# Expert weights of each tile: from copies by VectorE to DMAs at a register address

### What does this kernel compute?

```python
def _L1_ffn_ref(x, Wr, br, ln_g, ln_b, W1, b1, W2, b2):
    xt = x.reshape(N, D)                       # N = 16384, D = 128, hidden 512, 8 experts
    top_p, top_idx = jax.lax.top_k(jax.nn.softmax(xt @ Wr + br, axis=-1), 2)
    weights = top_p / top_p.sum(axis=-1, keepdims=True)
    xn = layernorm(xt)
    xe = xn[None, :, :] * ln_g[:, None, :] + ln_b[:, None, :]
    h = gelu(einsum('end,edh->enh', xe, W1) + b1[:, None, :])
    y = einsum('enh,ehd->end', h, W2) + b2[:, None, :]
    ...
    return (weights[:, :, None] * sel).sum(axis=1)   # sel: the token's rows of y

x = x + _L0_conv_ref(_gn(x), ...)
t = to_tokens(x)
t = t + _L1_attn_ref(_ln_t(t), ...)
t = t + _L1_ffn_ref(_ln_t(t), ...)
```

### Which lines change?

VectorE no longer copies the weights and biases of a tile. SyncE loads them, for the tile after next, from HBM at an address that it reads from the expert table: W1 with its bias (258 KB) and W2 with its bias (320 KB). W2 is read from the input; W1 is scaled and its bias computed in SBUF during the first images, and both are stored to `w1_dram`, from which the tiles load them. W2 and its bias are no longer kept in SBUF.

```diff
         psum = ctx.enter_context(nc.psum_tensor("psum", [P, 8, 512], F32))
         slots_dram = nc.dram_tensor("slots_dram", (EXPERTS * REGION + SLOTS, ROW), F32, kind="Internal").ap()
+        w1_dram = nc.dram_tensor("w1_dram", (P, EXPERTS, HIDDEN + CHUNKS), F32, kind="Internal").ap()
         y_dram = nc.dram_tensor("y_dram", (2 * TOKENS, P), F32, kind="Internal").ap()
...
         wts = sb("wts", [wwidth])
         C = {k: cst[:, a:b] for k, (a, b) in ccol.items()}
         W = {k: wts[:, a:b] for k, (a, b) in wcol.items()}
-        w1_all = sb("w1_all", [EXPERTS, HIDDEN])
-        w2_all = sb("w2_all", [EXPERTS, HIDDEN])
-        b2_all = sb("b2_all", [EXPERTS, P])
+        w1_all = sb("w1_all", [EXPERTS, HIDDEN + CHUNKS])
         t_all = sb("t_all", [IMAGES * POS])
         wt1 = sb("wt1", [IMAGES * TILES])
         wt2 = sb("wt2", [IMAGES * TILES])
...
         used[0] = 0
-        W1C = [cut(HIDDEN) for _ in range(2)]
-        W2C = [tiles(cut(HIDDEN), CHUNKS) for _ in range(2)]
-        B1C = [cut(CHUNKS) for _ in range(2)]
-        B2C = [cut(P) for _ in range(2)]
+        W1B = [cut(HIDDEN + CHUNKS) for _ in range(2)]
+        W2B = [cut(HIDDEN + P) for _ in range(2)]
+        W1C = [buf[:, 0:HIDDEN] for buf in W1B]
+        B1C = [buf[:, HIDDEN:HIDDEN + CHUNKS] for buf in W1B]
+        W2C = [tiles(buf[:, 0:HIDDEN], CHUNKS) for buf in W2B]
+        B2C = [buf[:, HIDDEN:HIDDEN + P] for buf in W2B]
         XT = [cut(SLOTS) for _ in range(2)]
         H = [tiles(cut(CHUNKS * SLOTS), CHUNKS) for _ in range(2)]
         YS = [tiles(cut(SLOTS), SUB) for _ in range(2)]
...
             for n in range(2):
                 sp.dma_start(X[n], x[n]).then_inc(x_in[n], 16)
             sp.dma_start(tids[:, :], tid).then_inc(tid_in, 16)
-            sp.dma_start(w1_all[:, :, :], w1).then_inc(ffn_in, 16)
-            sp.dma_start(w2_all[:, :, :], w2).then_inc(ffn_in, 16)
-            sp.dma_start(b2_all[:, :, :], b2).then_inc(ffn_in, 16)
+            sp.dma_start(w1_all[:, :, 0:HIDDEN], w1).then_inc(ffn_in, 16)
             sp.wait_ge(prepped, 1)
             sp.dma_start(slots_dram[EXPERTS * REGION:EXPERTS * REGION + SLOTS].rearrange("(p j) r -> p j r", p=P),
...
             sp.wait_ge(dummy_in, 16)
             sp.wait_ge(pads_in, 16 * EXPERTS)
-            def load_slots(ahead):
-                t, r, q = ahead(0)
+            sp.wait_ge(w1_stored, 16)
+
+            def load_up(t, r, q):
+                p = q % 2
+                e = sp.value_load(e_tab[0:1, ds(t, 1)], min_val=0, max_val=EXPERTS - 1)
+                if some(CHUNKS * (t - 1)):
+                    sp.wait_ge(h_psum, CHUNKS * (t - 1))
+                if some(CHUNKS * (t - 1)):
+                    sp.wait_ge(h_ready, CHUNKS * (t - 1))
+                sp.dma_start(W1B[p], w1_dram[:, ds(e, 1), :].rearrange("p o h -> p (o h)")).then_inc(w1_in[p], 16)
+
+            def load_down(t, r, q):
+                p = q % 2
+                e = sp.value_load(e_tab[0:1, ds(t, 1)], min_val=0, max_val=EXPERTS - 1)
+                if some(t - 1):
+                    sp.wait_ge(y_psum, t - 1)
+                if some(t - 1):
+                    sp.wait_ge(y_ready, t - 1)
+                sp.dma_start(W2B[p], w2b[:, ds(e, 1), :].rearrange("p o h -> p (o h)")).then_inc(w2_in[p], 16)
+
+            def load_slots(t, r, q):
                 at = sp.value_load(row_tab[0:1, ds(t, 1)], min_val=0, max_val=EXPERTS * REGION)
                 if some(16 * SUB * r):
                     sp.wait_ge(y_done[q], 16 * SUB * r)
                 sp.dma_start(XS[q][:, :, :], slots_dram[ds(at, SLOTS)].rearrange("(p j) r -> p j r", p=P)
                              ).then_inc(xs_in[q], 16)
-            tile_turns(sp, load_slots)
+            for q in range(2):
+                load_up(q, 0, q)
+                load_down(q, 0, q)
+            for q in range(RING - 1):
+                load_slots(q, 0, q)
+
+            def tile(ahead):
+                if ahead(2):
+                    load_up(*ahead(2))
+                if ahead(RING - 1):
+                    load_slots(*ahead(RING - 1))
+                if ahead(2):
+                    load_down(*ahead(2))
+
+            tile_turns(sp, tile)
             for q in range(RING):
                 sp.wait_ge(y_done[q], 16 * SUB * len(range(q, FFN_TILES, RING)))
...
             def bias(o, rows, stop=False):
                 return mm(o, onesb[0:3, :], rows[0:3, :], stop=stop)
+            def up_bias():
+                pe.wait_ge(ffn_in, 16)
+                for e in range(EXPERTS):
+                    for c in range(CHUNKS):
+                        last = mm(PSB[:, 2 * P + e * CHUNKS + c:2 * P + e * CHUNKS + c + 1],
+                                  w1_all[:, e, c * P:(c + 1) * P], W["ln_bT"][:, e:e + 1])
+                last.then_inc(lnb_psum, 1)
+
             def b_query(n, h, p):
+                if isinstance(n, int) and n == 0:
+                    up_bias()
                 pe.wait_ge(prepped, 1)
                 pe.wait_ge(ut_ready, 2 * n + 2)
                 if some(n):
...
             turns(pe, turn_body)
-            pe.wait_ge(ffn_in, 48)
-            pe.wait_ge(kvo_ready, IMAGES)
-            for e in range(EXPERTS):
-                for c in range(CHUNKS):
-                    last = mm(PSB[:, e * CHUNKS + c:e * CHUNKS + c + 1], w1_all[:, e, c * P:(c + 1) * P],
-                              W["ln_bT"][:, e:e + 1])
-            last.then_inc(lnb_psum, 1)
-
             PX, PH, PY = psum[:, 0, :], psum[:, 1:5, 0:SLOTS], [psum[:, 5, :], psum[:, 6, :]]
...
             def up(t, r, q):
                 p = q % 2
                 pe.wait_ge(xt_ready, t + 1)
-                pe.wait_ge(w1_ready, t + 1)
+                pe.wait_ge(w1_in[p], 16 * (r * (RING // 2) + q // 2 + 1))
                 for c in range(CHUNKS):
                     if some(CHUNKS * (t - 1) + c + 1):
                         pe.wait_ge(h_ready, CHUNKS * (t - 1) + c + 1)
...
             def down(t, r, q):
                 p = q % 2
                 pe.wait_ge(h_ready, CHUNKS * (t + 1))
-                pe.wait_ge(w2_ready, t + 1)
+                pe.wait_ge(w2_in[p], 16 * (r * (RING // 2) + q // 2 + 1))
                 if some(t - 1):
                     pe.wait_ge(y_ready, t - 1)
                 for j in range(SUB):
...
                     act_of(UT[:, half * 512:(half + 1) * 512], PU, ACT.Copy).then_inc(ut_ready, 1)
                 return step
+            def up_scale():
+                act.wait_ge(lnb_psum, 1)
+                for e in range(EXPERTS):
+                    last = act_of(w1_all[:, e, 0:HIDDEN], w1_all[:, e, 0:HIDDEN], ACT.Copy,
+                                  scale=W["ln_gT"][:, e:e + 1])
+                last.then_inc(w1_scaled, 1)
+                act.wait_ge(w1_scaled, 2)
+                act.dma_start(w1_dram, w1_all[:, :, :]).then_inc(w1_stored, 16)
+
             def b_query(n, h, p):
+                if isinstance(n, int) and n == 1:
+                    up_scale()
                 act.wait_ge(bq_psum, n + 1)
                 if some(n):
                     act.wait_ge(qt_psum, n)
...
             turns(act, turn_body)
-            act.wait_ge(lnb_psum, 1)
-            for e in range(EXPERTS):
-                last = act_of(w1_all[:, e, :], w1_all[:, e, :], ACT.Copy, scale=W["ln_gT"][:, e:e + 1])
-            last.then_inc(w1_scaled, 1)
-
             PX, PH = psum[:, 0, 0:SLOTS], psum[:, 1:5, 0:SLOTS]
             act.wait_ge(tab_ready, 1)
...
                 p = q % 2
                 if some(t - 1):
                     act.wait_ge(y_psum, t - 1)
-                act.wait_ge(w1_ready, t + 1)
                 for c in range(CHUNKS):
                     act.wait_ge(h_psum, CHUNKS * t + c + 1)
                     act_of(H[p][:, c, :], PH[:, c, :], ACT.Gelu, bias=B1C[p][:, c:c + 1]).then_inc(h_ready, 1)
...
                     dv.wait_ge(kn_psum, n)
                 v.tensor_reduce(k4s, K4.rearrange("p t c -> p c t"), AX.X, ALU.add).then_inc(k4_sums, 1)
+            def up_bias():
+                dv.wait_ge(lnb_psum, 1)
+                v.tensor_tensor(w1_all[:, :, HIDDEN:HIDDEN + CHUNKS],
+                                W["b1"].rearrange("p (e c) -> p e c", e=EXPERTS),
+                                PSB[:, 2 * P:2 * P + EXPERTS * CHUNKS].rearrange("p (e c) -> p e c", e=EXPERTS),
+                                ALU.add).then_inc(w1_scaled, 1)
+
             def b_query_scale(n, h, p):
-
+                if isinstance(n, int) and n == 0:
+                    up_bias()
                 dv.wait_ge(q2_ready, n + 1)
                 v.tensor_scalar(slo, q2s, EPS_NORM, EPS_NORM * EPS_DIV, ALU.mult, ALU.add).then_inc(s_lo, 1)
                 dv.wait_ge(s_lo, 2 * n + 1)
...
             then(v.tensor_scalar(e_tab[:, :], e_of[:, :], float(EXPERTS - 1), None, ALU.min))
             dv.drain().then_inc(tab_ready, 1)
-            dv.wait_ge(lnb_psum, 1)
```

(45 more changed lines are left out.)

### What did one profiled run look like?

One profiled execution on the slowest core, in us unless ns is written; L12 is line 12 of the kernel. 1 busy time (PEld: TensorE's weight loads), 2 busy tenths in 40 slices (PEclk: granted clock), 3 DMA queues, 4 the chain that ended last, 5 costly groups with the idle time before them and its releaser, 6 DMA issues.

```text
span 1284.4 us, 27448 instructions
## 1 busy us (share of the span) xinstructions
PE 1096.8 (85%) x6986; PEld 957.4 (75%) x6986; DVE 743.5 (58%) x2904; ACT 718.1 (56%) x2045; POOL 660.4 (51%) x612
## 2 busy tenths in 40 slices
PE   4689999989898998997566999999999999999343
PEld 3467777777776776775455999999999999999232
DVE  5367877777777776776442444444444444444587
ACT  2357777766677676775323555555555555555122
POOL 0012576667666666686673555555555555555100
PEclk9699999988899998998757999999999999999655
DMA  6000111101111110010122222222222222221797
GB/s 238 17 17 18 34 47 50 44 32 51 51 43 44 44 50 24 32 37 33 38 81 72 74 67 71 70 71 73 68 71 70 68 73 66 75 67 55 202 334 250
DMA packets 76388, 93.78 MB, mean 73 GB/s; under 512 B 12156, under 2 KB 63366, under 8 KB 76064
## 3 DMA queue, kind: packets, MB, share of 16 engines
q1 hardware_dynamic: 57184, 50.56, 14.0%
q0 software_dynamic: 16832, 34.12, 7.9%
q10 hardware_dynamic: 2304, 8.39, 1.7%
HBM read 49.33 MB, written 44.60 MB: 73 GB/s over the span
## 4 chain that ended last, share of the span: by engine, by line
PE 61%; issue 11%; POOL 8%; DVE 7%; SPq 5%; ACT 3%; DMA 1%; DVEq 0%; POOLq 0%; ACTq 0%
PE psum L359 57%; POOL slots_dram L1395 6%; SPq L344 5%; PE psum L362 4%; ACT arena L665 3%; POOL arena L1356 1%; DVE arena L1041 1%; DVE arena L1070 1%; DMA arena<-y_dram 1%; DVE arena L1001 1%; DVE arena L1046 1%; ACT xn L665 0%; DVE arena L1101 0%; DVE arena L1014 0%; DVE arena L1331 0%
## 5 line engine op out<-in xcount | busy, mean ns | idle before, releaser
L359 PE MATMUL psum<-arena 128*128 128x128 f32 (+2 forms) x4264 | 663.2, 307 | 13.4 <-DVE arena L1015 8.4
L359 PEld LDWEIGHTS psum<-arena 128*128 128x128 f32 x4264 | 607.1, 196 | 53.3 <-DVE arena L1015 11.6
L665 ACT ACTIVATE arena<-psum 128x128 f32<-128x128 f32 (+4 forms) x647 | 273.4, 455 | 401.6 <-PE psum L362 297.3
L1438 POOL DMA_INDIRECT y_dram<-arena x270 | 268.7, 995 | 247.5 <-DVE arena L1309 187.8
L1395 POOL DMA_INDIRECT slots_dram<-xn,pos x256 | 257.9, 1007 | 78.5 <-issue 78.2
L665 ACT ACTIVATE arena<-psum,arena 128x256 f32<-128x256 f32 x540 | 237.8, 474 | 3.8 <-PE psum L359 2.2
L362 PE MATMUL psum<-cst,arena 128*128 128x128 f32 x782 | 138.6, 303 | 90.2 <-DVE arena L1336 56.8
L362 PEld LDWEIGHTS psum<-cst,arena 128*128 128x128 f32 x782 | 105.0, 157 | 104.5 <-issue 69.7
L1356 POOL TENSOR_TENSOR arena<-arena,m_half 128x1 f32<-128x1 f32 (+2 forms) x48 | 97.0, 2021 | 127.5 <-DVE arena L989 90.3
L1309 DVE TENSOR_TENSOR arena<-psum,arena 128x256 f32<-128x256 f32 x135 | 57.3, 424 | 156.6 <-PE psum L359 156.6
L1289 DVE COPY arena<-w_all 128x512 f32 x135 | 74.0, 548 | 92.1 <-ACT arena L665 76.0
(11 more groups left out here) (143 smaller groups left out, 1011.1 us busy)
## 6 DMA issues: line engine op xcount, KB each, us to landing
arena<-slots_dram SPq DMA_DIRECT2D x135, 132.0 KB, 2.1
arena<-y_dram SPq DMA_DIRECT2D x32, 512.0 KB, 9.2
arena<-in_x SPq DMA_DIRECT2D x16, 512.0 KB
out_dram<-xn ACTq DMA_DIRECT2D x16, 512.0 KB, 6.3
y_dram<-arena POOLq DMA_INDIRECT x270, 2.3
w_all<-in_w SPq DMA_DIRECT2D x2, 2048.0 KB, 12.6
slots_dram<-xn,pos POOLq DMA_INDIRECT x256, 2.3
slots_dram<-pad SPq DMA_DIRECT2D x9, 132.0 KB, 2.0
```

Source lines behind the costliest of these rows:

```text
L359: return nc.tensor.matmul(o, lhsT, rhs, start=start, stop=stop)
L665: return nc.scalar.activation(o, i, f, **kw)
L1438: g.indirect_dma_start(y_dram, bass.IndirectOffsetOnAxis(ap=XS[q][:, j, P:P + 1].bitcast(U32), axis=0), YS[q % 2][:, j, :], None, bounds_c ...
```

### What were the times without the change?

| what | before |
|---|---|
| time, median of 3 runs (lowest to highest) | 1285.67 us (1285.09 to 1289.52) |
| span of the profiled execution | 1284.4 us |
| images, some 0 to 680 us | TensorE busy 0.91 of 96 to 300 us |
| expert tiles, some 685 to 1190 us | TensorE busy 200.0 of 200 us, 70 GB/s by DMA |
| combining, some 1190 to 1284 us | VectorE busy 62.7 of the last 74 us |
| SyncE's queue of rows and y, q1 | 57,184 packets, 50.56 MB |
| GpSimd's indirect queue, q0 | 16,832 packets, 34.12 MB |

### Faster or slower?

New time over old: 1.194, so slower.

The kernel after takes 1536.57 us (median of 4 runs, 1532.73 to 1545.36), beside 1286.49 us for the kernel before in the same runs: a ratio of 1.194, 95% interval 1.192 to 1.197. It is 250 us slower; 65 us were forecast.

What follows compares the result with a forecast made beforehand. TensorE set the expert stage's time, 3.7 us a tile; a sync-engine loop would make it 4.1, adding 54 us. With 5 at the stage's start and 6 in the first images, 65 us: 1351 us, range 1305 to 1415.

Steps and rivals of the forecast that it cites:

- VectorE's copies were hidden: Expert stage: VectorE's weight copies run in its idle time beside TensorE's 3.7 us a tile; removing them shortens nothing.
- a loop over the write-back: Sync engine, expert stage: load_slots waits for a write-back, weight loads stand behind it; four tiles, 4.1 us each, 54 us.
- the size of the loop: Expert stage: write-back 4.5, loads 4.8 and TensorE 7.0 sum to 16.3 us for four tiles.
- The write-back: Loop's first term, from bias add of y to landed write: 4.1 us, an estimated 4.5 with other waits.
- The landing of the up weights: Within the loop's 4.8 us for loads: an estimated 2.5 us for 258 KB behind two others.
- `up` and `down` to the next add: Loop's last term on TensorE: up and down of two tiles and one set of transposes, 7.0 us.
- Contention and a lower clock: Expert stage: contention with the writes, or a lower clock once TensorE has gaps, would add more; no size given.
- The issue of a load: Loop's loads on the sync engine: two, each some 1.15 us from register read to issue.
- The first images: Start of the kernel: bias matmuls, scaling and store added there cost an estimated 6 us.
- the loads of two tiles' weights ahead of the first rows: Start of the expert stage: loads before the first rows add about 5 us.
- The strongest other side: Expert stage keeps 3.7 us a tile, first images absorb their additions: 1286 us; chance of same 0.09.

### Why was the prediction wrong?

**The main cause.** The change put the weights' loads into SyncE's one queue behind a wait that had been harmless. A rows' load waits there for the write-back of the tile eight before, which mattered to nobody while only rows, seven tiles ahead, stood behind it. Now the up weights stand behind it, so that write-back, two issues, a landing, `up` and `down` became a loop over three tiles: 6.3 + 2.45 + 3.1 + 3.9 = 15.8 us, and the expert stage went from 512.6 to 739.6 us, 227 of the 250 us. Proof by order and distance alone: with the same bytes, but the rows loaded five tiles ahead instead of seven, the kernel took 1423.57 us instead of 1536.57 (8 us of that in the images); with the up weights also requested one turn earlier 1305.33 us, and the stage 514.1 us.

**The direction and the wait were right.** The prediction said that VectorE's copies were hidden, so that taking them away gives nothing, and that the in-order sync engine would close a loop over the write-back. With the loop open TensorE needs 3.72 us a tile without the copies, as it did with them.

**The step that failed: the size of the loop.** The prediction had 16.3 us for four tiles, 4.1 each and 54 us in all; the trace shows 15.8 us for three, and the stage became 227 us longer.

- The loop was closed one tile late. TensorE runs `up` of the next tile and then `down` of the present one, so late up weights hold up the write-back of the tile *before* theirs; the prediction followed the path on to `down` of their own tile. With its own terms the shorter loop is 4.5 + 4.8 + 3.3 = 12.6 us for three, 4.2 each, 17 us over 135 tiles. This matters little.
- The write-back was put at 4.5 us and measured 6.3. Of these 1.8 us, 0.7 are a misread row of the kernel before. The prediction put the first write 0.5 us after the start of the add, from an add at 906.68 us and a write at 907.20. Each tile has two writes, and that one is the second of the tile before, which begins thus:

```profile
903.05 0.42 DVE L1309 TENSOR_TENSOR arena<-psum,arena 128x256 f32<-128x256 f32 x1 [0.97 <-PE psum L359]
...
904.28 0.99 POOL L1438 DMA_INDIRECT y_dram<-arena  x1 [1.44 <-DVE arena L1309]
```

  With adds and writes paired in order over all 135 tiles, the first write begins 1.24 us after its add in the median and never less than 1.22, in both kernels.
- The other 1.1 us lie between the second write and the rows' load. The prediction took the write's landing at the 2.3 us of the kernel before, while beside the weights it is 3.2 to 3.3 us; with half of the weights' bytes it was 2.5. The Trainium skill, "DMA: Bandwidth & Descriptors", section "SWDGE vs HWDGE vs iDMA", says that GpSimd's and SyncE's DMAs feed different internal queues of one DMA engine, which takes them by turns. The later landing beside more of SyncE's bytes fits that; the turns themselves no run here shows.
- The landing of the up weights was put at 2.5 us and measured 3.1 in the loop, where they are requested 1.3 us after 320 KB of down weights; with half of both it was 2.1. `up` and `down` to the next add were put at 3.3 and took 3.9.
- With 0.15 us more for the issues these terms add (1.8 + 0.15 + 0.6 + 0.6) / 3 = 1.05 us a tile, about 140 us over 135 tiles. In a loop every term counts in full on each turn.
- Contention and a lower clock once TensorE has gaps were named and given no term. The contention is in the landings above. For the clock, a later window of the kernel after (start and end, busy us, granted clock, DMA share, GB/s):

```profile
1300.00:1400.00 100.00, 79.29 (x465) 70.33 (x463) 7.39 (x18) 38.70 (x89) 34.34 (x36) 0.90 0.53 151
```

  The 15.8 us are of a stretch at almost full clock. Averaged, the loop took 15.9 us from 900 to 1100 us at a granted clock of 0.99, 16.5 from 1100 to 1300 at 0.95, and 16.4 over 105 turns, which over 135 tiles is some 25 us more than at 15.8. In 21 of 128 recorded blocks of `up` and `down` from 740 to 1440 us TensorE took 5.3 to 5.5 us instead of 3.8. The one at 1306.04 us, for example, came after a wait of 3.0 us for the up weights, and the clock from 1300 to 1310 us was 0.83, a mean of the two levels of 1.2 and 2.4 GHz. In the reordered kernels it was 1.00 throughout the stage. How much of the 25 us is the clock's alone is not shown. Together 54 + 17 + 140 + 25 is some 235 us, beside the 227 measured.

**The issue of a load was sized well.** The prediction put two loads with a register read at 2.3 us; the loop shows 2.45. With the weights at a fixed address it was 0.99, and the kernel took 1441.62 us. The Trainium skill, "DMA: Bandwidth & Descriptors", section "Issuing engines are not separate DMA queues", calls the sequencer's time to start a DMA "usually small relative to the DMA itself". The run at a fixed address agrees, with 0.44 and 0.55 us beside a landing of 3.4; with the register read and the register address it is 1.1 to 1.3 us each beside a landing of 3.1, and there the measurement decides.

**The first images cost 18 us, not 6.** The first scatter starts at 164.0 us instead of 145.6. The tile view of the weights' buffer (durations min/median/max in ns, first and last start), and then two pieces of the chain of waits of the kernel after (start, us, what):

```profile
L392 PE MATMUL psum<-wts,w_all x64: 169/352/353, 64.3 to 75.2; 128*128 128x1 f32 x64
```

```profile
111.95 4.88 ACT w_all L700 x8
...
116.85 0.40 ACTq L760
```

The bias matmuls take 11.2 us of TensorE, the scaling 4.9 of ScalarE and its store 0.4, and all of it is on the chain, 16.5 us. The lag does not follow that sum exactly: the same GpSimd operations start 3.0 us later already ahead of the matmuls (48.44 instead of 45.46 us; the granted clock from 34 to 42 us was 0.50 instead of 0.93, for a reason that is not traced), 14.6 behind them (85.38 instead of 70.76) and 18.3 behind the scaling (128.64 instead of 110.31). Nor is it the same in each execution: in the five profiled kernels with this part the last scatter starts 10 to 20 us later than in the kernel before. Most of the matmuls run at 352 ns; the granted clock was 0.50, the lower level of 1.2 GHz, from 72 to 80 us. In the kernel before the same work stood between the images and the expert tiles (653 to 672 us), while TensorE and ScalarE waited there for GpSimd's last scatters, so it was free. Together with the loads of two tiles' weights ahead of the first rows (5 us, as forecast) it is what is left in the reordered kernel, where the last scatter starts 14 us later and which is still 1.6% slower than before.

**The strongest other side did not come.** By it the stage would have kept 3.7 us a tile, with loads issued in a few tenths of a us and landed within the 3.3 us that the loop was thought to leave, and the first images would have hidden their additions. Even at a fixed address issues and landing took some 1.0 and 3.4 us.

### What carries over to other kernels?

Before a load is put into an engine's queue, list the waits of everything ahead of it there: the load inherits them all, and a wait that was harmless for a load seven tiles ahead is fatal for one that is needed next. Give each request such a place and such a lead that the waits ahead of it are over when its turn comes; here that took the loss from 19.4% to 1.6%, with not a byte less (the Trainium skill, "DMA: Bandwidth & Descriptors", section "Rules for kernel authors", advises to issue early and wait late; the run agrees, with landings of 3.3 us and TensorE busy for 479.4 of 480 us). Where a loop is suspected, count its tiles along the program order of the engine at its end, pair each event with its own tile before taking a duration from a timeline, and sum the loop with landings under the traffic that the change itself brings.

### What did the runs show of the hardware?

SyncE's issue of a load is not small: each DMA instruction itself is shown with 0.33 us, but with a register read and a register address the two weights' loads followed at 1.1 to 1.3 us each, and at a fixed address at 0.44 and 0.55. And 578 KB a tile more, at 228 GB/s in all, did not slow TensorE: it kept 3.72 us a tile at full clock while the DMA engines were busy for 78% of the time.
